# State-space stage: all convolution inputs in a group's first two tiles, gate ahead of taps, C in two places; skip on TensorE, decay product on GpSimd

### What does this kernel compute?

```python
def mamba2_block(x, ...):                      # 2048 rows, D_INNER 256, 4 heads of 64, state 64
    z, xBC, dt = split(x @ W_in)
    conv = conv_b + sum((xp[:, k:k + L, :] * conv_w[:, k] for k in range(4)))
    xh, Bmat, Cmat = split(silu(conv))         # 256, 64, 64
    dt = softplus(dt + dt_bias)
    ...                                        # chunks of 128 rows
    Lmat = exp(segsum(dA))
    Y_diag = einsum('bcln,bcsn,bhcls,bcshp->bclhp', Cc, Bc, Lmat, xdt)
    ...                                        # states carried from chunk to chunk
    Y_off = einsum('bcln,bchpn,bhcl->bclhp', Cc, prevs, exp(A_cum))
    Y = (Y_diag + Y_off + xh * D[:, None]) * silu(z)
    return rmsnorm(Y) @ W_out @ W_lin + b_lin
```

### Which lines change?

The products for the next group's convolution go to three banks, two of them beside tile 0 and the third beside tile 1. VectorE does the gate of a tile first and then the three taps in a row; the activations move to tiles 2 and 3, ahead of the tile's sums. For this x and C of the convolution's output have two places each, which the groups use in turn. The skip becomes two products with a diagonal matrix of D in TensorE's accumulation. The decay product `mix` goes from VectorE to GpSimd, which no longer makes the skip. The warming products in `front` go from 26 to 10, and ScalarE takes the tanh first in a tile.

```diff
         def conv_bank(g, q):
-            return q if g is FIRST else 5
+            return q if g is FIRST else 4 + q
...
+        conv_c = [expert_in[0:NS, 1536:2048], rows[0:NS, 2 * DI:4 * DI]]
+        conv_x = [expert_in[:, 0:1024].rearrange("p (q n) -> p q n", q=2), part(1024).rearrange("p (q n) -> p q n", q=2)]
...
# TensorE: conv_in, front, body
                     on_chunk(pe, g, "m_rows", 3)
-                    pe.wait_ge(S("m_conv_seed"), g * NQ + (NQ + q))
-                    pe.sem_inc(S("seen"), 1)
+                    if q == 2:
+                        pe.wait_ge(S("m_cb_masked"), g + 1)
...
                     pe.wait_ge(S("m_cb_masked"), g + 1)
-                warm(pe, 6, 42 if g is FIRST else 26)
+                    pe.wait_ge(S("m_conv_seed"), g * NQ + 2 * NQ)
+                warm(pe, 6, 42 if g is FIRST else 10)
...
                     for h in range(NH):
-                        mm = pe.matmul(ps[:, i % 2, h * HD:(h + 1) * HD], mixm[:, i % 2, h * P:(h + 1) * P],
-                                       x_dt[:, i % 2, h * HD:(h + 1) * HD], start=True, stop=True)
+                        pe.matmul(ps[:, i % 2, h * HD:(h + 1) * HD], mixm[:, i % 2, h * P:(h + 1) * P],
+                                  x_dt[:, i % 2, h * HD:(h + 1) * HD], start=False, stop=False, skip_group_check=True)
+                    for q in range(2):
+                        mm = pe.matmul(ps[:, i % 2, q * P:(q + 1) * P], conv_x[g % 2][:, q, i * P:(i + 1) * P],
+                                       skip_diag[:, q, :], start=False, stop=True, skip_group_check=True)
                     mm.then_inc(S("m_y_parts"), 1)
...
-                    if not last and i < NQ:
-                        conv_in(g, i)
+                    if not last and i < 2:
+                        for q in ((0, 1), (2,))[i]:
+                            conv_in(g, q)
...
# ScalarE: body
                 for i in range(4):
+                    if not last and i >= 1:
+                        tanh(g, i - 1)
                     if not (last and i == 3):
                         decays(g, i + 1)
+                    if not last and i < NQ:
+                        seed(g, i)
                     if i >= 1:
                         copy_turned(i - 1)
-                    if not last and i < NQ:
-                        seed(g, i)
-                    if not last and i >= 1:
-                        tanh(g, i - 1)
-                    if i >= 1:
                         tail(i - 1)
...
# GpSimd: body
+            def mix(g, i):
+                pool.wait_ge(S("m_cb_masked"), g + i // 4 + 1)
+                on_chunk(pool, g, "m_decay", i)
+                on_chunk(pool, g, "m_y_parts", i - 2)
+                pool.tensor_tensor(mixm[:, i % 2, :].rearrange("p (h l) -> p h l", h=NH),
+                                  decay[:, i % 2, :].rearrange("p (h l) -> p h l", h=NH),
+                                  cb_masked[:, i % 4, :].unsqueeze(1).to_broadcast([P, NH, P]), ALU.mult)\
+                    .then_inc(S("m_mix"), 1)
...
-                    on_chunk(pool, g, "m_y_skip", i - 2)
-                    pool.tensor_tensor(x_skip[:, i % 2, :].rearrange("p (h d) -> p h d", h=NH), x3,
-                                       small_in[:, 2, :].unsqueeze(2).to_broadcast([P, NH, HD]), ALU.mult)\
-                        .then_inc(S("m_x_skip"), 1)
+                    if i == 0:
+                        mix(g, 0)
                     on_chunk(pool, g, "m_x_dt", i)
...
+                    if i < 3:
+                        mix(g, i + 1)
                     if not (last and i >= 2):
                         tri_times(g, i + 2)
...
# VectorE: masked, body
                 dve.wait_ge(S("m_cb"), g + 2)
+                if g is not FIRST:
+                    on_chunk(dve, g, "m_mix", 3)
...
-                    if i < 3:
-                        mix(g, i + 1)
-
                     on_chunk(dve, g, "m_state", i - 1)
...
+                    if not last and i == 2:
+                        silu(g, 0)
+                    if not last and i == 3:
+                        silu(g, 2)
+                        silu(g, 3)
                     on_chunk(dve, g, "m_y_parts", i)
...
                     dve.tensor_tensor(y_b[:, :], y_a[:, :], ps[:, b, 0:DI], ALU.add).then_inc(S("m_y_sum"), 1)
-                    if not last and i < NQ:
-                        tap(g, i, 0)
                     on_chunk(dve, g, "m_y_sum", i)
-                    on_chunk(dve, g, "m_x_skip", i)
...
-                    dve.tensor_tensor(y_b[:, :], y_b[:, :], x_skip[:, b, :], ALU.add).then_inc(S("m_y_skip"), 1)
-                    if not last and i < NQ:
-                        tap(g, i, 1)
-                    on_chunk(dve, g, "m_y_skip", i)
                     dve.tensor_tensor(y_gated[:, b, :], y_b[:, :], z_gate[:, bass.ds(g * 4 + i, 1), :], ALU.mult)\
                         .then_inc(S("m_y_gated"), 1)
                     if not last:
                         if i < NQ:
-                            tap(g, i, 2)
-                        if i:
-                            silu(g, i - 1)
+                            for k in range(HALO):
+                                tap(g, i, k)
+                        if i == 2:
+                            silu(g, 1)
...
                 if not last:
-                    silu(g, 3)
                     masked(g)
-                    mix(g, 4)
```

More of the change, by code:

```diff
@@ L138, in program, with part @@
         comb_dram = {L: nc.dram_tensor(f"comb_{L}", [E, N], F32, kind="Internal").ap() for L in ("L0", "L2")}
+        rows = sb("rows", [P, 5 * DI])
         o = [0]
-        def part(n, rows=P):
+        def part(n, high=P):
             o[0] += n
             assert o[0] <= 8 * N
-            return big[0:rows, o[0] - n:o[0]]
-        conv_raw = part(4 * 516).rearrange("p (q n) -> p q n", q=4)
-        conv = part(4 * 512).rearrange("p (q n) -> p q n", q=4)
+            return big[0:high, o[0] - n:o[0]]
+        conv_raw = part(3 * 516).rearrange("p (q n) -> p q n", q=3)
+        conv = part(3 * 512).rearrange("p (q n) -> p q n", q=3)
         z_gate = part(NT * DI).rearrange("p (i d) -> p i d", d=DI)
@@ L156, in program @@
         x_decayed = part(2 * DI).rearrange("p (b n) -> p b n", b=2)
-        x_skip = part(2 * DI).rearrange("p (b n) -> p b n", b=2)
         y_gated = part(2 * DI).rearrange("p (b n) -> p b n", b=2)
@@ L160, in program @@
         state = part(2 * DI, 64).rearrange("p (b n) -> p b n", b=2)
+        skip_diag = part(2 * P).rearrange("p (q c) -> p q c", q=2)
+        conv_c = [expert_in[0:NS, 1536:2048], rows[0:NS, 2 * DI:4 * DI]]
+        conv_x = [expert_in[:, 0:1024].rearrange("p (q n) -> p q n", q=2), part(1024).rearrange("p (q n) -> p q n", q=2)]
         Gf = G[:, :, :, :].rearrange("p s i c -> p (s i c)")
@@ L165, in program @@
         conv_out = expert_in[:, :].rearrange("p (q n) -> p q n", q=4)
-        rows = sb("rows", [P, 5 * DI])
         y_a, y_b, y_square = rows[:, 0:DI], rows[:, DI:2 * DI], rows[:, 4 * DI:5 * DI]
@@ L978, in program @@
         CHUNKS = ["m_turned", "m_rows", "m_tri_dA", "m_segsum", "m_decay", "m_mix", "m_x_dt", "m_x_decayed",
-                  "m_x_skip", "m_y_parts", "m_state_new", "m_state", "m_y_sum", "m_y_skip", "m_y_gated",
+                  "m_y_parts", "m_state_new", "m_state", "m_y_sum", "m_y_gated",
                   "m_yT_turned", "m_yT", "m_out", "m_y_rows", "m_square"]
@@ L1021, in turn @@
                 for q in range(2):
-                    pe.transpose(ps[:, 4 + i % 2, q * P:(q + 1) * P], conv_out[:, q, i * P:(i + 1) * P], ident[:, :])
+                    pe.transpose(ps[:, 4 + i % 2, q * P:(q + 1) * P], conv_x[(g + 1) % 2][:, q, i * P:(i + 1) * P],
+                                 ident[:, :])
                 pe.transpose(ps[:, 4 + i % 2, DI:DI + NS], conv_out[0:NS, 2, i * P:(i + 1) * P], ident[0:NS, 0:NS])\
@@ L1041, in front @@
                     mm = pe.matmul(ps[:, 6, i * P:(i + 1) * P], conv_out[0:NS, 2, i * P:(i + 1) * P],
-                                   conv_out[0:NS, 3, i * P:(i + 1) * P], start=True, stop=True)
+                                   conv_c[(g + 1) % 2][:, i * P:(i + 1) * P], start=True, stop=True)
                 mm.then_inc(S("m_cb"), 1)
@@ L1059, in mamba_tensor @@
             front(FIRST)
+            pe.wait_ge(S("m_diag"), 2)
             def body(g, last):
@@ L1079, in body @@
                     on_chunk(pe, g, "m_y_sum", i - 2)
-                    pe.matmul(ps[:, i % 2, DI:2 * DI], conv_out[0:NS, 3, i * P:(i + 1) * P], state[:, i % 2, :],
+                    pe.matmul(ps[:, i % 2, DI:2 * DI], conv_c[g % 2][:, i * P:(i + 1) * P], state[:, i % 2, :],
                               start=True, stop=True)
@@ L1148, in rows @@
                         on_chunk(act, g, "m_state_new", i)
-                        on_chunk(act, g, "m_x_skip", i)
+                        on_chunk(act, g, "m_x_decayed", i)
```

(30 more changed lines are left out.)

### What did one profiled run look like?

The page is one execution under the profiler, slowest core; times in us unless marked ns, Lnnn a source line. Parts: engine busy times, 40 slices in busy tenths (PEclk is TensorE's granted clock), DMA queues, the critical chain, the costliest instruction groups (busy, mean ns, idle before and its releaser), DMA issues.

```text
span 977.5 us, 15506 instructions
## 1 busy us (share of the span) xinstructions
PE 903.1 (92%) x5615; PEld 736.2 (75%) x5615; DVE 702.2 (72%) x1417; ACT 574.8 (59%) x969; POOL 193.5 (20%) x196
## 2 busy tenths in 40 slices
PE   5998999989989888896999999999989999997898
PEld 4998778869976555555667887777779999973567
DVE  3897699848977886864455677777646889978761
ACT  5886788648746442423015888888645687733330
POOL 3001122000012675642300111220000000017700
PEclk9999999989999897977999999999997999999999
DMA  9940342100000000001002131111000000004001
GB/s 193 213 67 1 103 163 108 44 1 1 1 2 1 1 1 1 1 1 44 1 1 92 43 109 64 65 65 57 1 1 1 1 2 1 1 1 168 1 1 44
DMA packets 29707, 40.75 MB, mean 42 GB/s; under 512 B 4704, under 2 KB 25840, under 8 KB 27312
## 3 DMA queue, kind: packets, MB, share of 16 engines
q1 hardware_dynamic: 21312, 31.38, 9.7%
q0 software_dynamic: 8320, 8.39, 5.2%
HBM read 46.97 MB, written 1.18 MB: 49 GB/s over the span
## 4 chain that ended last, share of the span: by engine, by line
PE 70%; DVE 13%; issue 6%; POOL 5%; ACT 3%; DMA 2%; DVEq 0%; SPq 0%; POOLq 0%; ACTq 0%
PE ps L731 25%; PE ps L457 22%; PE ps L1443 4%; PE ps L323 3%; DMA adjT<-in_adjT 2%; POOL big L1754 2%; PE ps L1682 1%; PE ps L428 1%; DVE big L1293 1%; DVE h_parts L859 1%; DVE stats L273 1%; PE ps L761 1%; PE ps L757 1%; PE ps L1085 1%; PE ps L331 1%
## 5 line engine op out<-in xcount | busy, mean ns | idle before, releaser
L457 PE MATMUL ps<-G,big 128*128 128x129 f32 x2048 | 236.6, 276 | 3.8 <-DVE big L609 3.6
L457 PEld LDWEIGHTS ps<-G,big 128*128 128x128 f32 x2048 | 232.8, 193 | 5.3 <-DVE big L609 5.2
L609 DVE SCALAR_TENSOR_TENSOR big<-big,F,adjT 128x512 f32<-128x512 f32 x256 | 183.7, 747 | 33.9 <-PE ps L457 14.1
L521 ACT ACTIVATE big<-ps,KF 128x512 f32<-128x512 f32 x256 | 158.7, 700 | 25.6 <-DVE big L609 22.1
L731 PE MATMUL ps<-h_parts,w_parts 128*128 128x512 f32 x576 | 163.3, 393 | 3.6 <-DVE h_parts L859 3.5
L731 PE MATMUL ps<-hT_parts,w_parts 128*128 128x512 f32 x576 | 163.2, 394 | 0.0
L859 DVE TENSOR_TENSOR h_parts<-big,h_parts 128x1024 fp32r<-128x1024 f32 x96 | 124.3, 1295 | 49.6 <-ACT h_parts L801 49.5
L796 ACT ACTIVATE big<-ps,b_T 128x512 f32<-128x512 f32 x192 | 131.5, 687 | 38.6 <-PE ps L731 38.6
L731 PEld LDWEIGHTS ps<-h_parts,w_parts 128*128 128x128 f32 x576 | 106.5, 188 | 31.0 <-DVE h_parts L859 5.8
L731 PEld LDWEIGHTS ps<-hT_parts,w_parts 128*128 128x128 f32 x576 | 109.1, 190 | 23.0
L801 ACT CAST h_parts<-big 128x1024 fp32r<-128x1024 f32 x96 | 100.9, 1051 | 4.5 <-ACT big L796 0.3
(11 more groups left out here) (300 smaller groups left out, 1207.0 us busy)
## 6 DMA issues: line engine op xcount, KB each, us to landing
big<-comb_L SPq DMA_DIRECT2D x16, 1024.0 KB, 4.9
adjT<-in_adjT POOLq DMA_DIRECT2D x8, 1024.0 KB, 30.9
expert_in<-in_L_ffn_W SPq DMA_DIRECT2D x16, 256.0 KB, 5.0
adjT<-in_L_hyinT SPq DMA_DIRECT2D x1, 2336.0 KB, 10.0
expert_in<-in_L_ffn_W SPq DMA_DIRECT2D x16, 128.0 KB, 4.5
x<-in_x SPq DMA_DIRECT2D x4, 256.0 KB, 4.6
adjT<-in_L_hyoutT SPq DMA_DIRECT2D x1, 1024.0 KB, 4.9
out<-x SPq DMA_DIRECT2D x4, 256.0 KB, 2.3
```

The source lines that it names most:

```text
L457: mm = pe.matmul(ps[:, b0 + i // 2, i % 2 * VC:(i % 2 + 1) * VC], PR[:, j % SLOTS, i * P:(i + 1) * P], G[:, sign, j, :], start=(j == 0 and ...
L521: act.activation(scaled[:, j % AHEAD, :], ps[:, 6 + k % 2, :], ACT.Identity, bias=0.0, scale=KF[:, sign, j:j + 1]).then_inc(S("scaled"), 1)
L609: dve.scalar_tensor_tensor(PR[:, j % SLOTS, :], scaled[:, j % AHEAD, :], F[:, sign, j:j + 1], adjT[:, j, c * 512:(c + 1) * 512], ALU.min i ...
```

### What were the times without the change?

| | us |
|---|---|
| time, median of 3 runs | 978.11 (975.57 to 980.07) |
| profiled execution, its own time | 979.31 |
| span in the profile | 977.5 |
| TensorE busy | 903.1 (92%) |
| VectorE busy | 702.2 (72%) |
| ScalarE busy | 574.8 (59%) |
| GpSimd busy | 193.5 (20%) |

### What was expected?

The prediction saw no engine full in the long groups, VectorE least idle, and much of the rest a chain at the group's end. It summed 3 x (4.4 + 3 + 1 - 4) - 2 = 11.2 us, so 967 us, range 955 to 980.

### Did it help?

The kernel needs nearly the same time, 0.43% more.

The changed kernel took 983.49 us (median of 22 runs, 976.08 to 989.97) against 980.06 us before (22 runs, 975.19 to 982.92). The ratio is 1.0043, with a 95% interval of 1.0025 to 1.0060: slower by 0.4%, where 1.1% faster had been forecast. The profiled execution took 987.04 us, with a span of 985.2 us. It was the third longest of the 22, so the two traces lie 7.7 us apart where the medians lie 3.4 apart.

What follows compares the result with a forecast made beforehand.

Steps and rivals of the forecast that it cites:

- work taken off VectorE: In each long state-space group, four decay products and four skip additions leave VectorE, saving some 4.4 us per group.
- the group's end: At each long group's end, turns and C-B product run beside the last tile, saving perhaps 3 of 8 us.
- shorter waits: In each long group, fewer waits for the first seed give about 1 us, an estimate without a row.
- late products on GpSimd: In each long group, decay products delayed on GpSimd now hold TensorE; 4 us per group taken off.
- What bounds the stage: In the long state-space groups no engine is full; VectorE is least idle, 26.6 of 34.8 us busy.
- The decay product's two terms: Per long group: four decay products of 0.69 us each saved on VectorE, against 4 us lost to delays on GpSimd.
- The clock: TensorE may wait at a lower clock (0.84 and 0.71) with fewer warming products; part of the last group's 2 us net.
- The skip: Two small products more per tile on TensorE, about 0.61 us at full clock; part of the last group's 2 us net.
- The way to the other side: GpSimd starved in every tile by contiguous taps, 2 us more in each of 12 tiles; the kernel takes 991 us.

### Why was the prediction wrong?

The main cause of the loss is the decay product's move from VectorE to GpSimd. With this move alone undone (the product back on VectorE, behind the gate), the changed kernel took 972.8 instead of 983.5 us; with this move alone made, the kernel before took 986.8 instead of 979.6 us. Everything else in the change together made the kernel faster by 0.7% (ratio 0.9929, 0.9901 to 0.9956), and the move took more than that back.

For each of the three long groups the prediction counted 4.4 us of work taken off VectorE, 3 us at the group's end and 1 us of shorter waits as gains, and 4 us for late products on GpSimd as a loss; for the last group it took off 2 us. That made 11.2 us, where the kernel became 3.4 us slower. Of these 14.6 us about 7 are the move (10.7 us lost instead of 3.9 net), and about 8 are the rest (some 7 us gained instead of 15.1).

- **What bounds the stage.** The prediction said that no engine is full and VectorE is the least idle. It misread its own row: in the third group VectorE was busy for 26.6 of 34.8 us and TensorE for 30.4, and TensorE was the busier one in all four groups. VectorE did hold TensorE up before the change, for 10.9 us in the stage. After it TensorE waited 0.6 us for VectorE, and VectorE stood 29.9 us at its first read of a tile's product from TensorE, instead of 2.6. The sum counted all that left VectorE as time saved.
- **The decay product's two terms: the step that failed.** The prediction booked some 2.7 us per group as saved on VectorE (four products of 0.69 us) and 4 us per group as lost to late products on GpSimd, a net loss of 3 x 1.3 = 3.9 us. The runs show a net loss of 10.7 us. The saving hardly came: with the product on GpSimd VectorE was busy for 80.67 us in the stage, with it back on VectorE for 84.55. That is 3.9 us less, though 13.5 us of decay products had left, since VectorE's other instructions took 9.6 us longer in all (a tap 0.93 instead of 0.79 us); single rows show this beside GpSimd, as a 64x256 product of 1.49 instead of 0.41 us. The move made alone shows the same: 4.9 us less for 14.2 us of decay products. The loss of 4 us was set without a row for this product. It took 1.32 us in the mean on GpSimd, and 1.27 us even while VectorE stood, where the prediction had taken 1.04 from another product; back on VectorE it took 0.90. And GpSimd's next triangular product, from which TensorE forms the next segment sum, waits behind it.
- **How the loss comes about, as far as shown.** That a late product now holds TensorE was forecast, and it did: TensorE waited 8.4 us for triangular products that were late behind the decay product. Putting the triangular product first removed that wait and gave back 3.0 us (980.5 us). Putting the exponential ahead of the tanh cut the wait to 2.8 us and gave back nothing clear of the noise (981.8 us). So a late decay product finds another wait to appear in, and the waits' sum is no measure of its cost. How the 10.7 us divide between the longer product, its place in GpSimd's queue, VectorE's longer instructions and the clock was not measured.
- **The clock.** The prediction named a lower clock through fewer warming products. In the traces the granted clock of the last two groups was 0.77 and 0.71, after 0.84 and 0.74 before; but the trace of the changed kernel is of the run with the lowest mean granted clock of the program among its 22 (0.955, as a share of full speed). In the median this mean clock was 0.9625 for the changed kernel and 0.958 for the kernel before (44 runs), so it did not fall. With 26 warming products instead of 10 it was 0.960, and the kernel took 989.7 us. The move's cost is not the clock alone: made alone, it cost 7.2 us at the same median of 0.958. Runs of the changed kernel with a mean clock of 0.967 took 978.9 to 981.0 us, those of the kernel with the product back on VectorE with 0.968 took 972.7 and 973.0, some 7 us less at nearly the same clock. The other 4 us go with lower clocks (0.955 to 0.972 over the changed kernel's 22 runs, 0.963 to 0.977 over the four others). How the two parts depend on each other stays open.
- **The group's end.** Three of 8 us were to be saved at each of three ends by running the turns and the C-B product beside the last tile. In the changed kernel the three ends took 29.4 instead of 29.9 us, 0.4 us saved instead of 9. The activations were early, but at two of the three ends TensorE reached the turns only some 1.5 us after the last gate began. With the decay product on VectorE it was there 0.4 us after it and twice 0.7 us before it, and the ends took 23.9 us (7.36, 8.85 and 7.69). So the overlap exists, but not all of these 6 us are its worth, since the clock was higher at the second and third end (0.77 and 0.90, after 0.68 and 0.79 in the kernel before). The first end had a clock of 1.00 in all three traces; it took 8.39 us before, 8.42 in the changed kernel and 7.36 with the product back: 1.0 us of the 3 that were forecast.
- **The skip.** Its products were put at 0.61 us per tile and booked only in the last group, 2 us net. They took 12.0 us on TensorE in the 60 of 64 instructions that the trace holds, 0.8 us per tile, in all groups; left out, the kernel took 977.9 us, 5.6 less. This term was too small by more than half.
- **The way to the other side** was named: GpSimd late in every tile, 991 us. The kind was right, though not the cause that was given: no decay product took longer than 1.50 us beside the contiguous taps, and the move cost 7.2 us without them too.

Apart from the move, the forecast gain was 3 x (1.7 + 3 + 1) - 2 = 15.1 us and about 7 came (0.71% of 980 us). Much of these 7 us goes with the clock as well: with the product back on VectorE its median was 0.968, in the kernel before 0.958, and the four runs of the kernel before with 0.967 or 0.968 took 972.6 to 976.5 us, against 972.7 and 973.0. Whether those parts of the change raised the clock is not shown. The forecast range of 955 to 980 us missed the 983.5 us by 3.5.

The Trainium skill has a rule for such a choice ("GPSIMD Engine Reference", section 4.1, Engine selection): elementwise work on two inputs belongs on VectorE, and GpSimd is about two times slower at them. The trace agrees: the decay product took 1.27 us on GpSimd while VectorE stood, and 0.69 on VectorE without hindrance, 1.8 times. Sixteen products are 9.3 us longer by these two rows. That this is near the 10.7 us lost proves nothing, as not every product is waited for and VectorE's own instructions became longer too.

### What carries over to other kernels?

Before work is moved off an engine, read from the same row whether it is the busiest, and ask which engine is the limit once the work is gone. Then ask whether the receiver stands in the chain from tile to tile: an engine with 20% busy time over the span can still be the wrong one, if what it makes is waited for in every tile and the rest of its queue stands behind it. What leaves an engine is not what it gains, if its other instructions run longer beside the receiver: here 13.5 us left and 3.9 were gained. A change of many parts is to be taken apart: here one part cost 10.7 us and hid the 7 that the others gained. A wait that disappears from the list of waits is no gain until the time falls.

### What did the runs show of the hardware?

TensorE's granted clock moved between its two levels (2.4 and 1.2 GHz, shown as 1.00 and 0.50) several times within a stage in which the engine was mostly busy. After the change it was at 0.50 from 403 to 409 us, after TensorE had stood for 2.27 us, and again from 417 to 433 us, after a wait of 1.18 us:

```profile
399.00:401.00 2.00, 0.16 (x2) 0.00 (x0) 2.00 (x4) 1.24 (x4) 2.00 (x2) 1.00 0.00 0
...
403.00:405.00 2.00, 2.00 (x7) 1.12 (x6) 1.93 (x3) 0.27 (x1) 1.16 (x1) 0.50 0.00 0
...
415.00:417.00 2.00, 0.82 (x4) 0.74 (x4) 0.00 (x0) 1.61 (x6) 1.45 (x2) 0.76 0.00 0
417.00:419.00 2.00, 2.00 (x7) 1.12 (x6) 0.00 (x0) 0.76 (x2) 0.58 (x1) 0.50 0.00 0
```

Eight small matmuls (L1090) took 1.10 us at the higher level (at 347.89 us) and 1.97 at the lower (at 418.56). By group the clock of the stage was 0.71 to 0.92 in the trace of the changed kernel and 0.93 to 0.96 in that with the decay product back on VectorE; these are the runs with the lowest and the highest mean clock of their kernels, so the traces show the difference larger than it is in the median.

A VectorE instruction with both operands in SBUF became longer beside GpSimd: a 64x256 product took 1.49 us beside a decay product and 0.41 where GpSimd was quiet. A 128x256 product with one operand in PSUM kept its 0.41 us beside a triangular product.
